# Attention scores from two fp32r parts in 32 rows a head, with resident stacks filled by copies inside SBUF

### Which function is being tuned?

```python
x = x + 0.5 * L0_ffn(layernorm(x))     # ffn0a: 8 experts of 512, top 2
x = x + L0_attn(layernorm(x))          # attn0
x = x + 0.5 * L0_ffn(layernorm(x))     # ffn0b
x = x + 0.5 * L1_ffn(layernorm(x))     # ffn1a: 8 experts of 256, gated
x = x + L1_attn(layernorm(x))          # attn1
x = x + 0.5 * L1_ffn(layernorm(x))     # ffn1b

def L0_attn(x):                        # x [1, 2048, 128], 16 heads of 8
    q, k, v = l2norm(heads(x @ Wq.T + bq)), l2norm(heads(x @ Wk.T + bk)), heads(x @ Wv.T + bv)
    scores = clip(q @ k.T / sqrt(16), -5, 5);  scores = where(causal, -10000, scores)
    return (softmax(scores / 1.5) @ v @ Wo.T + bo) * 0.5

def L1_attn(x):                        # 16 heads of 8, no causal mask
    q, k, v = (x @ qkv_w.T + qkv_b, by head) * head_mask
    return softmax(q @ k.T / sqrt(8)) @ v @ fc_w.T + fc_b
```

### What was edited?

Each operand is split into two fp32r parts. A head has 32 rows: for each of its 8 features three rows with parts (queries high, high, low; keys high, low, high) and one extra row (zeros or the two parts of the maximum on the query's side, ones on the key's). Four heads lie one above the other in the 128 partitions, and all 16 heads stay in SBUF. The stacks are filled by DMA copies from SBUF to SBUF of 32 rows of 512 columns each, 96 of them in a layer, and the extra rows by two DMAs from DRAM ahead of them. The buffer of parts (PT) holds two tiles, so ScalarE's first parts of tile 2 wait for the copies of tile 0. The values stay where the projection left them, 9 columns a head with the column of ones in place, and GpSimd's staging goes. In attn0 the two masks of a unit come behind its two score matmuls. TensorE, SyncE (and VectorE in attn0) run attention without loops.

```diff
@@ -23,9 +23,11 @@
 HG = 4
 NHG = H // HG
 VW = 32
-PARTS = 3
-TERMS = PARTS * PARTS * HD
...
+RH = 32
+RSTEP = RH // HD
+COPIES = ((0, 0, 1), (0, 1, 0))
+NCOPY = len(COPIES[0])
+MPARTS = 2
 E = 8
 F0 = 512
 C0 = F0 // P
...
@@ -73,16 +74,15 @@
         def at(name, kb, shape, dt):
             return nc.alloc_sbuf_tensor_at(name, shape, dt, offset=base + kb * KB)
-        STK = at("STK", 0, [P, 4 * 4 * T], BF16)
+        STK = [at(f"STK{w}", 32 * w, [P, NHG, T], F32R) for w in range(2)]
         SCR = at("SCR", 64, [P, 3 * T], F32)
-        QKP = at("QKP", 88, [P, 2, PARTS, T], BF16)
+        PT = at("PT", 88, [P, 2, 2, 2, QT], F32R)
         WS = at("WS", 0, [P, 2, E * (F0 + C0 * D)], F32R)
         HS = at("HS", 64, [P, 2, C0, 2, QT], F32R)
         XS = at("XS", 96, [P, 2, T], F32R)
-        VA = at("VA", 112, [P, NB, D], F32)
+        VA = at("VA", 104, [P, NB, H, HD + 1], F32)
         GTS = at("GTS", 112, [GROWS, T], F32R)
         CON = at("CON", 64, [GROWS, (E + 1) * P], F32)
-        VS = sb("VS", [P, NB, HG, VW])
         OS = sb("OS", [P, QT])
         IDN = sb("IDN", [P, P])
         SUMS = sb("SUMS", [P, 2, 2 * P - H])
...
         PS = ctx.enter_context(nc.psum_tensor("PS", [P, 8, QT], F32))
-        split_q = nc.dram_tensor("split_q", [2, PARTS * D, T], BF16, kind="Internal").ap()
-        split_k = nc.dram_tensor("split_k", [2, D * PARTS, T], BF16, kind="Internal").ap()
...
+        fill = nc.dram_tensor("fill", [2, P // RSTEP, T], F32, kind="Internal").ap()
+        max_dram = nc.dram_tensor("max_rows", [H, MPARTS, T], F32, kind="Internal").ap()
         def experts(buf, width, chunks):
...
@@ -247,83 +242,54 @@
                 load_experts(0, a["L0_ffn_w1"], a["L0_ffn_w2"], s_w0)
                 for dst, src in consts:
                     sp.dma_start(dst, src).then_inc(s_const, DMA)
-
-            def load_stacks(L, hg, t0, width, done):
...
+                sp.dma_start(fill, a["fill"]).then_inc(s_fills, DMA)
+                sp.wait_ge(s_fills, DMA)
+
+            def stack(hg, w, g, done):
+
+                cols = slice(g * QT, (g + 1) * QT)
+                for i, part in enumerate(COPIES[w]):
+                    src = PT[hg * RH:(hg + 1) * RH, g % 2, w, part, :].bitcast(F32)
+                    sp.dma_start(STK[w][i:P:RSTEP, hg, cols].bitcast(F32), src).then_inc(done, DMA)
+
+            def stacks(L):
+                q = s[L]
+                for w in range(2):
+                    src = fill[w].unsqueeze(1).broadcast_to([P // RSTEP, NHG, T])
+                    sp.dma_start(STK[w][RSTEP - 1:P:RSTEP, :, :].bitcast(F32), src).then_inc(s_rows, DMA)
+                for g in range(NQ):
                     for w in range(2):
                         sp.wait_ge(q["split"], 2 * g + w + 1)
-                        dst = (split_q[ATT[L]].rearrange("(i f) t -> f i t", i=PARTS) if w == 0 else
-                               split_k[ATT[L]].rearrange("(f i) t -> f i t", i=PARTS))
...
+                        stack(0, w, g, q[f"stk{g % 2}"])
+                    for hg in range(1, NHG):
+                        for w in range(2):
+                            stack(hg, w, g, q[f"rest{g % 2}"])
             sp.wait_ge(s["attn0"]["xtps"], NQ)
             sp.dma_start(spread, a["headspread"]).then_inc(s_spread, DMA)
-
-            split_out("attn0")
...
+            stacks("attn0")
             sp.wait_ge(s["ffn0b"]["ws"], E)
             load_experts(1, a["L1_ffn_W1"], a["L1_ffn_W2"], [s_w1])
-            split_out("attn1")
+            sp.wait_ge(s["ffn1a"]["o"], NQ)
+            stacks("attn1")
             A = s["attn1"]
             sp.sem_inc(A["md"], DMA)
-            sp.sem_inc(A["row"], DMA)
             def max_rows(n):
                 sp.wait_ge(A["ms"], n + 2)
-                rows = max_dram[bass.ds(n, 1), :, :].rearrange("o i (r c) -> r (o i) c", c=P)
-                sp.dma_start(rows, MS[:, :, :]).then_inc(A["md"], DMA)
...
+                rows = max_dram[n].rearrange("i (r c) -> r i c", c=P)
+                sp.dma_start(rows, MS[:, :, :].bitcast(F32)).then_inc(A["md"], DMA)
                 sp.wait_ge(A["md"], DMA * (n + 2))
-                src = max_dram[bass.ds(n, 1), :, :].rearrange("o i c -> (o i) c")
-                dst = QS[TERMS:TERMS + PARTS, :].rearrange("r (a n) -> r a n", n=QT)[:, bass.ds((n // 4 % 2) * (4 * NQ) + n % 4, HG, NQ), :]
...
+                if n:
+                    sp.wait_ge(A["row"], DMA * MPARTS * n)
+                hg, cols = n // NQ, slice(n % NQ * QT, (n % NQ + 1) * QT)
+                for i in range(MPARTS):
+                    dst = STK[0][RSTEP * i + RSTEP - 1:P:RH, hg, cols].bitcast(F32)
+                    sp.dma_start(dst, max_dram[n, i].rearrange("(h n) -> h n", h=HG)).then_inc(A["row"], DMA)
+
+            for n in range(NT1):
                 max_rows(n)
-            for hg in (2, 3):
-                sp.wait_ge(A["qk"], 2 * NB * NQ * (hg - 1))
...
             for g in range(NQ):
                 sp.wait_ge(s["ffn1b"]["bdone"], g + 2)
                 blocks = slice(g * BPT, (g + 1) * BPT)
...
@@ -502,65 +468,69 @@
                                     start=True, stop=True)
                 ins.then_inc(q["pr"], 1)
-            def scores(L, qcol, kcol, width, bank, part, diagonal=False):
-
...
+            def rows(j):
+                return slice(j * RH, (j + 1) * RH)
+
+            def scores(L, hg, q0, kb, width, bank, part, diagonal=False):
+
+                for i in range(2):
+                    j = 2 * part + i
+                    ins = pe.matmul(PS[:, bank + i, 0:width], STK[1][rows(j), hg, kb * P:(kb + 1) * P],
+                                    STK[0][rows(j), hg, q0:q0 + width], start=True, stop=True)
+                if diagonal:
+                    for i in range(2):
+                        ins = pe.matmul(PS[:, bank + i, 0:P], MASK[:, 0, :], MASK[:, 1, :], start=False, stop=True,
                                         skip_group_check=True)
                 ins.then_inc(s[L]["qk"], 1)
-            def values(L, buf, kb, c0, first, last):
+            def values(L, hg, buf, kb, c0, first, last):
                 for j in range(HG):
-                    ins = pe.matmul(PS[j * VW:(j + 1) * VW, 4, c0:QT], VS[:, kb, j, :], prob[:, buf, j, 0:QT - c0],
+                    ins = pe.matmul(PS[j * VW:j * VW + HD + 1, 4, c0:QT], VA[:, kb, hg * HG + j, :], prob[:, buf, j, 0:QT - c0],
                                     start=first, stop=last, skip_group_check=True)
                 ins.then_inc(s[L]["pv"], 1)
             def attn0():
                 L = "attn0"
                 q = s[L]
-                n_s = len(CAUSAL)
+                steps = [(hg, qt, kb) for hg in range(NHG) for qt, kb in CAUSAL]
                 pe.wait_ge(s_mask, 2)
-                with pe.Fori(0, NHG) as hg:
-                    par = (hg % 2) * (4 * T)
...
+                pe.wait_ge(s_rows, 2 * DMA)
+
+                def unit_scores(u):
+                    hg, qt, kb = steps[u // 2]
+                    c0 = max(0, kb - BPT * qt) * P
+                    if kb == 0 and u % 2 == 0 and hg < 2:
+                        pe.wait_ge(q[f"{'rest' if hg else 'stk'}{qt % 2}"], (NREST if hg else NSTK) * (qt // 2 + 1))
+                    if u >= 3:
+                        pe.wait_ge(q["ex"], u - 2)
+                    scores(L, hg, qt * QT + c0, kb, QT - c0, CBANK[u % 3], u % 2, kb >= BPT * qt)
+
+                def turn_out(n):
+                    pe.wait_ge(q["oev"], n + 1)
+                    pe.wait_ge(q["ao"], n + 1)
+                    for b in range(BPT):
+                        ins = pe.transpose(PS[:, 5, b * P:(b + 1) * P], OS[:, b * P:(b + 1) * P], IDN[:, :])
+                    ins.then_inc(q["ot"], 1)
+
+                for u in range(3):
+                    unit_scores(u)
+                pe.wait_ge(q["one"], 1)
+                for i, (hg, qt, kb) in enumerate(steps):
+                    n = hg * NQ + qt
+                    for u in (2 * i + 3, 2 * i + 4):
+                        if u < 2 * len(steps):
+                            unit_scores(u)
+                    j = kb - BPT * qt
+                    pe.wait_ge(q["ex"], 2 * i + 2)
+                    if i == 0:
+                        pe.wait_ge(q["vev"], NQ)
+                    elif kb == 0:
+                        pe.wait_ge(q["oev"], n)
+                    values(L, hg, i % 3, kb, max(0, j) * P, kb == 0, j == BPT - 1)
+                    if kb == TURN_STEP and n > 0:
+                        turn_out(n - 1)
+                turn_out(NT1 - 1)
             def attn1():
                 L = "attn1"
...
@@ -569,53 +539,47 @@
                 def free_bank(turn):
                     pe.wait_ge(q["mused"], turn + 1)
-                def place(n):
-
...
+                def max_unit(turn, n, quarter, k, i):
+
+                    free_bank(turn)
+                    hg, q0, j = n // NQ, n % NQ * QT + quarter * P, rows(k % HG)
```

(142 more changed lines are left out.)

191 lines of the change are left out of this document (19 added, 172 removed).

### What does the profiler show before the change?

How to read it: one execution, slowest core, us unless ns; L and a number is a source line. 1 busy time by engine, 2 the same in 40 slices (tenths; PEclk the granted TensorE clock), 3 DMA queues, 4 the chain that set the end, 5 groups by cost and what they waited for, 6 DMA issues and landing times.

```text
span 2116.3 us, 37227 instructions
## 1 busy us (share of the span) xinstructions
PE 1895.6 (90%) x9824; PEld 960.9 (45%) x9824; DVE 1511.6 (71%) x2638; ACT 1309.4 (62%) x1759; POOL 175.4 (8%) x170
## 2 busy tenths in 40 slices
PE   3999869999995999799949999999999999997998
PEld 2777633323324777677721223222222222324776
DVE  6888970000007888988889888888888888954887
ACT  1777738898882777645420666666666666674554
POOL 6000130000005000300050000000000000004000
PEclk9999979999996999889975999999999999997999
DMA  5000013201001000000022000200020000000000
GB/s 132 1 0 0 1 60 100 45 0 45 0 0 60 1 1 0 1 1 0 1 89 63 2 2 1 47 1 1 1 47 1 1 1 1 1 1 1 5 5 10
DMA packets 34607, 38.57 MB, mean 18 GB/s; under 512 B 8268, under 2 KB 29548, under 8 KB 34060
## 3 DMA queue, kind: packets, MB, share of 16 engines
q1 hardware_dynamic: 34504, 37.44, 6.8%
HBM read 29.89 MB, written 7.54 MB: 18 GB/s over the span
## 4 chain that ended last, share of the span: by engine, by line
PE 79%; DVE 12%; issue 4%; ACT 2%; SPq 1%; DMA 1%; DVEq 0%; POOL 0%; ACTq 0%
PE PS L519 18%; PE PS L509 16%; PE PS L385 15%; PE PS L403 12%; PE PS L582 11%; DVE PM L1036 3%; DVE XN L833 2%; PE PS L392 1%; PE PS L363 1%; PE PS L512 1%; ACT SCR L783 1%; PE PS L457 1%; DVE NT L829 1%; PE PS L347 1%; DVE ST L808 1%
## 5 line engine op out<-in xcount | busy, mean ns | idle before, releaser
L1036 DVE TENSOR_REDUCE PM<-PS 128x1 f32<-128x512 f32 x1024 | 646.0, 683 | 90.1 <-PE PS L582 66.0
L783 ACT ACTIVATE SCR<-PS 128x1024 f32<-128x1024 f32 x512 | 498.9, 1021 | 314.4 <-PE PS L509 313.1
L509 PE MATMUL PS<-STK 96*128 (+1 forms) x1664 | 477.0, 372 | 25.9 <-issue 11.7
L519 PE MATMUL PS<-SCR,VS 128*32 128x512 f32 (+1 forms) x3328 | 424.1, 582 | 0.4 <-ACT SCR L783 0.4
L385 PE MATMUL PS<-XS,WS 128*128 (+1 forms) x1536 | 394.8, 405 | 13.8 <-ACT XN L727 11.3
L582 PE MATMUL PS<-STK 96*128 (+1 forms) x1024 | 373.9, 400 | 34.0 <-DVE PM L1036 18.0
L714 ACT CAST HS<-XN 128x512 fp32r<-128x512 f32 x384 | 235.8, 618 | 179.3 <-DVE XN L908 179.3
L385 PEld LDWEIGHTS PS<-XS,WS 128*128 128x128 f32 x1536 | 298.2, 196 | 87.1 <-issue 18.4
L774 ACT ACTIVATE SCR<-PS 128x1024 f32<-128x1024 f32 (+3 forms) x320 | 268.8, 895 | 41.9 <-PE PS L512 30.7
L403 PE MATMUL PS<-HS,WS 128*128 128x512 f32 x1152 | 284.2, 391 | 8.2 <-DVE HS L912 8.2
L509 PEld LDWEIGHTS PS<-STK 96*128 (+1 forms) x1664 | 154.1, 98 | 293.0 <-issue 166.3
(11 more groups left out here) (126 smaller groups left out, 954.1 us busy)
## 6 DMA issues: line engine op xcount, KB each, us to landing
STK<-split_q SPq DMA_DIRECT2D x18, 384.0 KB
STK<-split_k SPq DMA_DIRECT2D x18, 384.0 KB
W<-in_L_ffn_w SPq DMA_DIRECT2D x16, 256.0 KB, 5.8
split_q<-QKP SPq DMA_DIRECT2D x8, 384.0 KB, 2.9
split_k<-QKP SPq DMA_DIRECT2D x8, 384.0 KB, 3.4
STK<-split_q SPq DMA_DIRECT2D x24, 96.0 KB
STK<-split_k SPq DMA_DIRECT2D x24, 96.0 KB
W<-in_L_ffn_W SPq DMA_DIRECT2D x8, 256.0 KB, 4.1
```

The costliest lines, as they stand in the source:

```text
L509: ins = pe.matmul(PS[:, bank + j, 0:width], KS[:, bass.ds(kcol + h * T, P)], QS[:, bass.ds(qcol + h * T, width)], start=True, stop=True)
L519: ins = pe.matmul(PS[j * VW:(j + 1) * VW, 4, c0:QT], VS[:, kb, j, :], prob[:, buf, j, 0:QT - c0], start=first, stop=last, skip_group_check ...
L783: nc.scalar.activation(prob[:, k % 2, 2 * part:2 * part + 2, :], PS[:, 2 * part:2 * part + 2, :], ACT.Exp, scale=SCALE1).then_inc(q["ex"], 1)
L1036: v.tensor_reduce(PM[:, (k % HG) * BPT + quarter, i:i + 1], PS[:, 5 + turn[1] % 3, :], AX_X, ALU.max).then_inc(q["mused"], 1)
```

### What were the times without the change?

| what | value |
|---|---|
| time, median of 3 | 2118.32 us (2115.84 to 2118.47) |
| span of the profiled execution | 2116.3 us |
| TensorE matmul busy | 1895.6 us, 90% |
| VectorE busy | 1511.6 us, 71% |
| ScalarE busy | 1309.4 us, 62% |
| GpSimd busy | 175.4 us, 8% |
| DMA moved | 38.57 MB in 34607 packets |
| attn0: first scores | 317.5 us |
| attn1: first max unit, first scores | 1105.8 us, 1154.7 us |

### Did it help?

Slower: a run takes 12.6% more time than it did.

The changed kernel takes 2382.66 us (median; 2376.27 to 2393.24) against 2118.39 us of the kernel before (median of four executions): 1.126 times as long, 95% interval 1.1225 to 1.1294. The forecast was 2038 us.

The account below looks back on a forecast made before the run. The prediction took TensorE to bound attn1's steps, VectorE close behind, and ScalarE's exps to bind attn0's full steps. Terms of -75 us (attn1), -28 us (attn0) and +23 us (preludes) gave -80 us: 2038 us, range 1990 to 2095.

Parts of the forecast that it names:

- Four heads in row groups run side by side, and the maxima on VectorE set the pace of attn1: -75 us: attn1: score matmuls of different heads overlap, VectorE's maxima bind, a tile falls from some 49 to 43 or 44 us.
- A step costs TensorE 2.3 us: attn1: with score matmuls of different heads side by side, a step takes TensorE about 2.3 us instead of 2.8 us.
- attn0, -28 us: attn0: exps already bind full steps; of ScalarE's 41.9 us idle, mostly behind the diagonal's masks, 28 us are saved.
- The preludes, +23 us: Ahead of attn0 and attn1: waits for copies, issued at about half a microsecond each, add 10 us and 13 us.
- The other side, 2190 us: Row groups do not overlap, fp32r matmuls cost 0.24 us, attn1's step grows 0.2 us: about 2190 us; slower: 0.12.

### Why was the prediction wrong?

The main cause of the outcome is TensorE's clock. In attn1 the changed kernel ran at a granted clock of 0.50 (the lower of the two levels, 1.2 GHz of 2.4) for nearly the whole stage, so that a step of 128 keys took 4.12 us instead of 2.8 us. With the score matmuls and the maxima's on all 128 rows, and nothing else altered in the code (it leaves out the separation of the heads), the clock in the steps was 1.00 and the kernel took 2154.67 us instead of 2382.66 us. That the clock sets the time is seen within one kernel: in the changed kernel's one spell at 1.00 a step took 2.67 us. The kernel before had 2118.39 us.

**Four heads in row groups run side by side, and the maxima on VectorE set the pace of attn1: -75 us.** The prediction expected this to make a step shorter. It is the step that failed; attn1's steps took 269 us more. The mechanism was half right: 32-row matmuls of different heads do start within 0.01 us, and in that spell at full clock VectorE was busy for 18.07 of 20 us. But the sum took the full clock for granted, and had no term for its loss. The profile's busy share does not show the loss (376.30 of 380 us at half clock); what the change took away is rows, 96 in a score matmul before and 32 after.

The runs that changed this point all moved the clock. With the score matmuls and the maxima's on 128 rows it was 1.00. With the four maxima of a step spread over four row groups, four executions took 2245.9 to 2388.61 us, with a clock over the whole execution of 0.82 in the quickest and 0.74 in the slowest (changed kernel: 2376.27 to 2393.24 us, 0.74 to 0.75). With two unused 128-row matmuls added to each step it was 0.78 in the mean of attn1, and the 109 us of added work cost 18 us. Values of 32 columns instead of 9 left it at 0.51. So the clock moved with the rows; by what rule is open.

The clock is not the only price of the packing. With only the maxima's matmuls on 128 rows the clock was 1.00 and the kernel took 2202.2 us. With only the other scores on 128 rows the clock was 1.00 for most of attn1, and still the kernel took 2385.43 us and attn1's steps 1007 us: a step has several changes between 32 and 128 rows, at 0.2 us each, and took 3.80 us at full clock.

The kernel before had a stretch at 0.50 too, its first maxima, where only score matmuls run:

```profile
1106.00:1145.00 39.00, 38.15 (x67) 6.80 (x66) 38.51 (x65) 0.00 (x0) 0.10 (x1) 0.50 0.48 118
```

It warns that the clock is not always granted while the profile calls TensorE busy. It says nothing of rows: with the maxima's matmuls on 128 rows the same stretch stood at 0.50 as well, and in both VectorE sets the pace, at 0.60 us a maximum. In the kernel before the clock rose within 10 us of the first steps; in the changed kernel it mostly did not.

The Trainium skill (TensorE: Matmul & The Clock Gate, "Why this matters for your kernels") has the full clock follow from keeping TensorE busy, and a fall in mid-kernel from idle gaps between bursts of matmuls. Here the clock stood at half while TensorE was busy for 376.30 of 380 us, and it fell from 1.00 at about 1607 us although no wait of TensorE since 1570 us was longer than 0.57 us; the measurement decides.

**A step costs TensorE 2.3 us.** This term of the sum was too small even at full clock, by 0.2 us: the step of 2.67 us held 0.15 us of waiting for VectorE. After 32-row matmuls that start side by side the next came 0.33 us later (1598.39 to 1598.72 us), not the 0.23 us of one, and going from 32-row matmuls to the values cost 0.2 us more. With the clock held, attn1 would still have gained less than 75 us: with the maxima spread, a step at full clock took 2.82 us with the tiles' borders against 3.03 us before, which over 256 steps is an estimate of 54 us.

**attn0, -28 us.** Right in kind, too large. From the first exp to the last values it took 314 us before (319.19 to 633.33 us) and 297 us after (327.80 to 624.85 us): 17 us less. The forecast 28 us were to come out of 41.9 us of ScalarE's idle time ahead of its exps, and that fell to 36.9 us only; what gave the rest was not traced. From 360 to 620 us the clock was 1.00 with the same 32-row scores. attn0 has no maxima; attn1's last tile, which has none either, also ran at 1.00. So one stage of a kernel can keep the clock while the next one loses it, with the same score matmuls.

**The preludes, +23 us.** Near in sum, but by two errors that met. One queue issues the copies at 0.59 us each, not half a microsecond, and ScalarE's parts of tiles 2 and 3 and the exps stand behind 48 of them. Part of the changed kernel's chain ahead of attn0:

```profile
321.90 0.59 SPq L253
322.54 0.59 SPq L253
323.18 2.08 DMA STK<-PT
...
325.88 0.61 ACT PT L695
...
327.80 1.03 ACT SCR L716
```

The first exp of attn0 came 8.6 us later (10 were forecast). From the last expert's matmuls of ffn1a to the first max unit of attn1 it took 45.8 us before (1060.04 to 1105.83 us) and 59.0 us after (1047.28 to 1106.28 us): 13.2 us more (13 were forecast). But GpSimd's memsets, which had held VectorE up in the kernel before (last section), went, and gave back 8 us in each prelude, which the forecast did not see. Without that the two would be about +38 us, an estimate from 21.8 and 2 x 8 us. That the sum came out near is luck.

The stages between the attentions, which the forecast left out, took 4.2 us less (from attn0's last turning of the output to ffn1a's last expert, 635.19 to 1060.04 us before and 626.62 to 1047.28 us after); why was not tested. With attn0's 17 us these gains offset the preludes, and attn1's scores begin at 1154.5 us in both kernels: the whole loss lies behind that.

With all scores on 128 rows 36 us remain over the kernel before. The first exp came 9 us later, attn0 took 8 us more, the stages from there to attn1's first scores 11 us and attn1's steps 8 us. An fp32r matmul of 512 columns takes 0.23 us against 0.215 us of a bf16 one; that this makes the two times 8 us is likely but was not shown.

**The other side, 2190 us.** That four heads' matmuls would not run side by side was given as the way to a slower kernel. The direction was named, but by another cause: the row groups do overlap. No path by way of the clock stood among the rivals.

Open: by what measure the clock is granted. The runs do not separate the rows of a matmul from how many matmuls overlap in time. All scores on 128 rows also changes what is summed; spreading the maxima and adding unused matmuls do not, and they moved the clock only in spells. These two kernels change over within one execution and from one execution to the next.

### What carries over to other kernels?

Small matmuls packed into row groups saved TensorE's time here only while the clock was granted, so price such a change at both clocks, and read the granted clock beside the busy share: here a busy share of 99% went with half the clock. Keep matmuls of one tiling together, as each change between 32 and 128 rows cost 0.2 us here, enough to use up the gain of a full clock. And count the copies that a buffer's reuse waits for: 48 DMAs of 64 KB at 0.59 us of issue are 28 us.

### What did the runs show that was not expected?

Two small operations of VectorE took far longer while GpSimd ran its memsets, though no semaphore ties them. Chain of waits of the kernel before, in the layernorm ahead of attn0:

```profile
259.46 2.66 DVE VE L822
...
262.96 0.18 DVE NT L828
...
263.17 5.85 DVE NT L829
...
269.04 0.18 DVE RS L830
```

The same operations in the changed kernel:

```profile
259.65 0.19 DVE VE L764
...
260.67 0.19 DVE NT L770
...
260.88 0.18 DVE NT L771
...
261.09 0.18 DVE RS L772
```

L829 is an operation on 128 x 16 elements; its neighbours take 0.18 us. It took 5.85 us while GpSimd's second memset of the stack's rows ran (262.03 to 268.98 us in the timeline of before) and ended with it; the changed kernel has no such memset there, and the operation takes 0.18 us. The same pair stood ahead of attn1 (5.85 us again). The Trainium skill (SBUF — State Buffer, "Who interferes with whom") says that VectorE's two-port forms, of which tensor_scalar can be one, and GpSimd lock each other out of a shared pair of ports for a whole instruction; this trace agrees: of the small operations on 128 x 16 elements beside these memsets only the two tensor_scalar ones (L822, L829) were held, the tensor_tensor one L828 was not. Their shorter times are 8 us in each prelude (2.66 and 5.85 us against 0.19 and 0.18 us). No run tried the memsets alone, so the cause rests on the times that coincide.
